# Rotary attention: values and softmax sums from one product, sums moved to their rows by two products per sequence

## The edit

The matrix that the exponentials are multiplied by now holds a member's values in its 8 columns of a block and ones in the 8 columns of its neighbour (member ^ 1), so one product gives values and sums. Even members add into the first half of bank PV and odd members into the second, and each half has values in the rows of its own members and sums in the rows beside them. Per sequence, two products with a permutation (sum_of) bring the sums to the rows of their values, ScalarE copies them, and the rest follows: reciprocals at members 2 and 3 instead of 1 and 2, four multiplications instead of two, and four products with Wu (by_parity, zeros in the foreign rows) instead of two. The products with Wu move to member 0 of the sequence after next, the last but one to after the loop. The buffer of sums and that of the normalised rows are doubled. For the last sequence VectorE read bank PV directly; now ScalarE copies the bank first.

```diff
         units = self.UNITS
-        self.zeroed, self.padded, self.keys_ready = g("zeroed", 1), g("padded", 1), g("keys", self.QG)
+        self.zeroed, self.padded, self.keys_ready = g("zeroed", 2), g("padded", 1), g("keys", self.QG)
         self.masked, self.v_placed, self.pv_ready = g("masked", units), g("v_placed", units), g("pv", units)
         self.scored, self.max_ready = g("scored", units), g("max", units)
...
         self.rescored, self.exp_ready = g("rescored", 2 * units), g("exp", 2 * units)
         self.sums_out, self.inverted = g("share", SEQS), g("inverted", self.PIECES * SEQS)
+        self.spread, self.spread_out = g("spread", SEQS), g("spread_out", SEQS - 1)
         self.normalised, self.out_ready = g("normalised", 2 * SEQS), g("out", 2 * SEQS)
         self.biased, self.done = g("biased", self.QG), g("done", SEQS)
...
         self.pads = a.take(4 * P)
         self.pad = [[self.pads[:, (2 * v + t) * P:(2 * v + t + 1) * P] for t in range(2)] for v in range(2)]
-        self.sums, self.inv, self.oT = a.take(2 * SEQ), a.take(SEQ), a.take(SEQ)
+        self.sums, self.oT = ([a.take(2 * SEQ) for _ in range(2)] for _ in range(2))
+        self.den, self.inv = a.take(SEQ), a.take(SEQ)
         self.end = [(self.done, 1), (self.biased, 1)]
...
     def result(self, s, t):
-        bank = self.SCORES if s == SEQS - 1 and t else self.BACK
+        bank = self.SCORES + t if s == SEQS - 1 else self.BACK
         return self.half_of(self.c.bank(bank)[:, SEQ:], t)
+
+    def parity(self, t, odd):
+
+        return t[:, odd * SEQ:(odd + 1) * SEQ]
     def piece(self, t, i):
...
         def turn_max(u):
-            if u and u % self.MEMBERS == 0 and u >= 2 * self.MEMBERS:
-
-                pe.wait_ge(self.done.sem, self.done.at(0, u // self.MEMBERS - 2))
+            s, member = divmod(u, self.MEMBERS)
+            if s and member == 2:
+
+                pe.wait_ge(self.spread_out.sem, self.spread_out.at(0, s - 1))
             pe.wait_ge(self.max_ready.sem, self.max_ready.at(0, u))
             for t in range(2):
...
             pe.wait_ge(self.v_placed.sem, self.v_placed.at(0, u))
             pe.wait_ge(self.exp_ready.sem, self.exp_ready.at(0, 2 * u + 1))
-            ones = w["ones_of"][:, member * self.BLOCK:(member + 1) * self.BLOCK]
             for k in range(2):
-                for at in range(2):
-                    for block in range(self.BLOCKS):
-                        i = pe.matmul(c.bank(self.PV)[self.rows(block), at * SEQ:(at + 1) * SEQ],
-                                      ones if at else self.Vm[s % 2][:, k, member, self.rows(block)],
-                                      self.PT[u % 2][block][:, k * SEQ:(k + 1) * SEQ],
-                                      start=member == 0 and k == 0 and at == 0,
-                                      stop=member == self.MEMBERS - 1 and k == 1 and at == 1)
+                for block in range(self.BLOCKS):
+                    i = pe.matmul(self.parity(c.bank(self.PV), member % 2)[self.rows(block)],
+                                  self.Vm[s % 2][:, k, member, self.rows(block)],
+                                  self.PT[u % 2][block][:, k * SEQ:(k + 1) * SEQ],
+                                  start=member == 0 and k == 0, stop=member == self.MEMBERS - 1 and k == 1)
             i.then_inc(self.pv_ready.sem, 1)
+
+        def spread(s):
+            pe.wait_ge(self.sums_out.sem, self.sums_out.at(0, s))
+            for odd in range(2):
+                i = pe.matmul(c.bank(self.BACK)[:, SEQ:], w["sum_of"][:, odd * P:(odd + 1) * P],
+                              self.parity(self.sums[s % 2], odd), start=not odd, stop=odd == 1)
+            i.then_inc(self.spread.sem, 1)
         def results(s):
             for t in range(2):
                 pe.wait_ge(self.normalised.sem, self.normalised.at(0, 2 * s + t))
-                pe.matmul(self.result(s, t), self.half_of(self.oT, t), w["WuT"],
-                          start=True, stop=True).then_inc(self.out_ready.sem, 1)
+                for odd in range(2):
+                    i = pe.matmul(self.result(s, t), self.half_of(self.oT[odd], t),
+                                  w["WuT"][:, odd * P:(odd + 1) * P], start=not odd, stop=odd == 1)
+                i.then_inc(self.out_ready.sem, 1)
         pe.wait_ge(self.halves_ready.sem, self.halves_ready.at(0, 2))
...
                 scores(u + 1)
             scores_again(u, 0)
-            if u >= 2 * self.MEMBERS - 1 and u % self.MEMBERS == self.MEMBERS - 1:
-                results(u // self.MEMBERS - 1)
+            s, member = divmod(u, self.MEMBERS)
+            if s > 1 and member == 0:
+                results(s - 2)
+            if s and member == 1:
+                spread(s - 1)
             if u:
                 values(u - 1)
             scores_again(u, 1)
+        results(SEQS - 2)
         values(self.UNITS - 1)
+        pe.wait_ge(self.done.sem, self.done.at(0, SEQS - 2))
+        spread(SEQS - 1)
         results(SEQS - 1)
...
         def take_sums(s):
-            act.wait_ge(self.normalised.sem, self.normalised.ago(0, 2 * s + 1, 2))
+            act.wait_ge(self.normalised.sem, self.normalised.ago(0, 2 * s + 1, 4))
             act.wait_ge(self.pv_ready.sem, self.pv_ready.at(0, (s + 1) * self.MEMBERS - 1))
-            act.activation(self.sums, c.bank(self.PV), ACT.Copy).then_inc(self.sums_out.sem, 1)
+            act.activation(self.sums[s % 2], c.bank(self.PV), ACT.Copy).then_inc(self.sums_out.sem, 1)
+
+        def take_spread(s):
+            act.wait_ge(self.inverted.sem, self.inverted.ago(0, self.PIECES * (s + 1) - 1, self.PIECES))
+            act.wait_ge(self.spread.sem, self.spread.at(0, s))
+            act.activation(self.den, c.bank(self.BACK)[:, SEQ:], ACT.Copy).then_inc(self.spread_out.sem, 1)
         for u in range(self.UNITS):
...
             if u and u % self.MEMBERS == 0:
                 take_sums(u // self.MEMBERS - 1)
+            if u > self.MEMBERS and u % self.MEMBERS == 1:
+                take_spread(u // self.MEMBERS - 1)
             exp(u, 1)
+        take_sums(SEQS - 1)
     def x_of(self, t, n):
...
         for Vm in self.Vm:
             i = pool.memset(Vm.rearrange("p k i c -> p (k i c)"), 0.0)
+        i.then_inc(self.zeroed.sem, 1)
+        pool.wait_ge(self.zeroed.sem, self.zeroed.at(0, 0))
+        for Vm in self.Vm:
+            for member in range(self.MEMBERS):
+                beside = member ^ 1
+                for k in range(2):
+                    i = pool.memset(Vm[:, k, member, :].rearrange("p (j x) -> p j x", x=self.BLOCK)
+                                    [:, :, beside * self.DIM:(beside + 1) * self.DIM], 1.0)
         i.then_inc(self.zeroed.sem, 1)
...
         def normalise(s):
             pool.wait_ge(self.out_ready.sem, self.out_ready.ago(0, 2 * s + 1, 2))
-            pool.wait_ge(self.inverted.sem, self.inverted.at(0, self.PIECES * (s + 1) - 1))
             for t in range(2):
-                pool.tensor_tensor(self.half_of(self.oT, t), self.half_of(self.sums, t), self.half_of(self.inv, t),
-                                   ALU.mult).then_inc(self.normalised.sem, 1)
+                pool.wait_ge(self.inverted.sem, self.inverted.at(0, self.PIECES * s + 2 * t + 1))
+                for odd in range(2):
+                    i = pool.tensor_tensor(self.half_of(self.oT[odd], t),
+                                           self.half_of(self.parity(self.sums[s % 2], odd), t),
+                                           self.half_of(self.inv, t), ALU.mult)
+                i.then_inc(self.normalised.sem, 1)
         def bias(n):
...
             if i == 0:
                 dve.wait_ge(self.normalised.sem, self.normalised.ago(0, 2 * s + 1, 2))
-            dve.wait_ge(self.sums_out.sem, self.sums_out.at(0, s))
-            dve.reciprocal(self.piece(self.inv, i), self.piece(self.sums[:, SEQ:], i)).then_inc(self.inverted.sem, 1)
+            dve.wait_ge(self.spread_out.sem, self.spread_out.at(0, s))
+            dve.reciprocal(self.piece(self.inv, i), self.piece(self.den, i)).then_inc(self.inverted.sem, 1)
         def add(s):
...
             dve.wait_ge(self.scored.sem, self.scored.at(0, u))
             maximum(u, 0)
-            if s > 1 and member == 0:
+            if s > 1 and member == 1:
                 add(s - 2)
             maximum(u, 1)
-            if s and member in (1, 2):
-                inverse(s - 1, 2 * member - 2)
+            if s and member in (2, 3):
+                inverse(s - 1, 2 * member - 4)
             shift(u)
-            if s and member in (1, 2):
-                inverse(s - 1, 2 * member - 1)
+            if s and member in (2, 3):
+                inverse(s - 1, 2 * member - 3)
         s = SEQS - 1
         add(s - 1)
-        dve.wait_ge(self.pv_ready.sem, self.pv_ready.at(0))
+        dve.wait_ge(self.spread.sem, self.spread.at(0, s))
         for t in range(2):
             for i in (2 * t, 2 * t + 1):
```

(21 more changed lines are left out.)

## The computation

```python
SEQLEN, K, HEADS = 256, 128, 16
q = rope(x @ Wq.T); k = rope(x @ Wk.T); v = x @ Wv.T
q, k, v = (z.reshape(b, t, h, s).transpose(0, 2, 1, 3) for z in (q, k, v))   # h = 16 heads, s = 8
dot = jnp.einsum('bhqd,bhkd->bhqk', q, k) / jnp.sqrt(jnp.float32(s))
att = jax.nn.softmax(dot, axis=-1)
out = jnp.einsum('bhqk,bhkd->bhqd', att, v)
out = out.transpose(0, 2, 1, 3).reshape(b, t, h * s)
return out @ Wu.T + bu
```

## The kernel as it stood

| what | value |
|---|---|
| timed runs, median (lowest to highest) | 1067.06 us (975.53 to 1083.9) |
| the profiled execution | 978.49 us, span of its slowest core 976.7 us |
| span of the other cores | 966.4 to 976.3 us |
| granted TensorE clock, mean by core | 0.946 to 0.958 |
| TensorE busy over the span | 860.3 us (88%) |
| VectorE, ScalarE, GpSimd busy | 663.5, 539.2, 340.6 us |
| rotary attention, from its first projection to the last addition | 812.3 to 921.3 us |
| the shift of a unit on VectorE (line 2873), mean of one | 0.42 us |
| TensorE busy there, 833.6 to 907.5 us | 73.90 of 73.90 us, clock 1.00 |

### One profiled run, no edit

How to read it: one execution, slowest core, us unless ns; L and a number is a source line. 1 busy time by engine, 2 the same in 40 slices (tenths; PEclk the granted TensorE clock), 3 DMA queues, 4 the chain that set the end, 5 groups by cost and what they waited for, 6 DMA issues and landing times.

```text
span 976.7 us, 14320 instructions; the slowest of 8 cores (966.4 to 976.7 us)
## 1 busy us (share of the span) xinstructions
PE 860.3 (88%) x4854; PEld 599.1 (61%) x4854; DVE 663.5 (68%) x1524; ACT 539.2 (55%) x1204; POOL 340.6 (35%) x493
## 2 busy tenths in 40 slices
PE   5999779999999988999888888768888998999888
PEld 3666557667667665666566663334446895666577
DVE  4777588888888846777563576789895426565332
ACT  2566568888888853566432327768671243444233
POOL 1354433443443431454421030468682306011120
PEclk9999889999999988999999999699999799999799
DMA  9200001000000000000000000000004000000000
GB/s 267 83 1 2 1 0 34 33 1 34 33 33 33 1 1 1 0 1 1 1 1 1 1 1 1 0 1 0 1 1 173 1 1 1 1 2 2 1 0 23
DMA packets 6552, 18.89 MB, mean 19 GB/s; under 512 B 336, under 2 KB 4688, under 8 KB 6352
## 3 DMA queue, kind: packets, MB, share of 16 engines
q1 hardware_dynamic: 6480, 17.98, 5.6%
HBM read 17.46 MB, written 0.52 MB: 18 GB/s over the span
## 4 chain that ended last, share of the span: by engine, by line
PE 52%; POOL 13%; issue 13%; DVE 10%; ACT 10%; DMA 1%; POOLq 0%; DVEq 0%; ACTq 0%
POOL residual L445 8%; PE banks L724 6%; PE banks L733 4%; PE banks L2698 3%; PE banks L2712 3%; PE banks L1814 3%; POOL norm L244 2%; ACT L762 2%; PE banks L2298 2%; PE banks L2306 2%; PE banks L2675 2%; PE banks L1805 2%; ACT arena L814 2%; PE banks L2346 2%; PE banks L1037 1%
## 5 line engine op out<-in xcount | busy, mean ns | idle before, releaser
L445 POOL TENSOR_TENSOR residual<-residual,arena 128x512 f32<-128x512 f32 x64 | 81.9, 1284 | 117.2 <-ACT arena L431 71.9
L2011 POOL TENSOR_TENSOR arena<-arena 128x512 f32<-128x512 f32 x64 | 80.0, 1278 | 64.9 <-ACT arena L1959 37.0
L393 PEld LDWEIGHTS banks<-arena 128*128 128x128 f32 x512 | 66.4, 191 | 33.6 <-DVE arena L520 21.6
L2117 DVE TENSOR_TENSOR_SCAN arena<-arena,banks 128x512 f32<-128x512 f32 x64 | 75.4, 1211 | 9.1 <-PE banks L1805 8.4
L422 ACT ACTIVATE arena<-arena 128x512 f32<-128x512 f32 x64 | 40.4, 631 | 66.4 <-DVE arena L506 66.4
L506 DVE TENSOR_SCALAR arena<-banks,w_l_ffn 128x512 f32<-128x512 f32 x64 | 48.0, 750 | 41.1 <-PE banks L384 41.0
L851 POOL TENSOR_TENSOR arena<-arena 128x128 f32<-128x128 f32 x64 | 30.3, 483 | 124.7 <-ACT arena L809 112.1
L431 ACT ACTIVATE arena<-banks,arena 128x128 f32<-128x128 f32 x256 | 71.9, 364 | 1.6 <-PE banks L393 1.6
L393 PE MATMUL banks<-arena 128*128 128x128 f32 x512 | 67.6, 276 | 3.6 <-DVE arena L520 3.6
L383 PE MATMUL banks<-arena 128*128 128x512 f32 x128 | 67.9, 613 | 0.0
L724 PE MATMUL banks<-arena 128*128 128x256 f32 x256 | 66.7, 396 | 1.2 <-ACT arena L796 1.2
(11 more groups left out here) (322 smaller groups left out, 2046.7 us busy)
## 6 DMA issues: line engine op xcount, KB each, us to landing
arena<-in_l_blocks SPq DMA_DIRECT2D x8, 774.5 KB, 4.4
arena<-in_l_experts SPq DMA_DIRECT2D x1, 4096.0 KB, 14.4
arena<-in_l_experts SPq DMA_DIRECT2D x1, 1920.0 KB, 15.3
w_l_attn<-in_l_attn SPq DMA_DIRECT2D x1, 772.0 KB, 16.5
w_l_ffn<-in_l_ffn SPq DMA_DIRECT2D x1, 769.0 KB, 16.0
arena<-in_l_experts SPq DMA_DIRECT2D x1, 768.0 KB, 9.1
w_l_attn<-in_l_attn SPq DMA_DIRECT2D x1, 712.0 KB, 13.7
residual<-in_x SPq DMA_DIRECT2D x1, 512.0 KB, 5.6
```

The source lines that it names most:

```text
L393: i = pe.matmul(c.bank(self.DOWN[n])[:, k * P:(k + 1) * P], self.act[b][:, k * P:(k + 1) * P], self.weights[e][:, 2 * P:3 * P], start=True ...
L445: pool.tensor_tensor(self.x(n), self.x(n), self.y[self.buffer(e, n)], ALU.add).then_inc(self.done.sem, 1)
L2011: pool.tensor_tensor(self.hc[k % 4], self.h[k % 4], self.C[n % 2], ALU.mult).then_inc(self.hc_ready.sem, 1)
L2117: dve.tensor_tensor_scan(self.h[k % 4], self.a[k % 8], c.bank(self.BU[m]), 0.0, ALU.mult, ALU.add).then_inc(self.h_ready.sem, 1)
```

## Forecast, written ahead of the run

The prediction took TensorE's in-order chain in rotary attention as the bound. From 976.5 us it summed -6 (products), +5.4 (GpSimd waits), +2 (clock) and +1.3 (tail) to about 979 us, range 971 to 987.

## On the chip

New time over old: 1.036, so slower.

The changed kernel takes 1.036 times as long as the kernel before, with a 95% interval of 1.026 to 1.045. Its ten timed executions have a median of 1015.82 us (1009.70 to 1064.21); the ten of the kernel before beside them have 1002.47 us (975.14 to 1083.90).

What follows compares the result with a forecast made beforehand.

Steps and rivals of the forecast that it cites:

- halved products, less the new ones: TensorE in rotary attention: halved value products save 7.5 us over 15 units; new spread and result products leave about 6 us.
- two waits for GpSimd: Scores of units 8 and 12: TensorE waits about 2.7 us each for GpSimd's multiplications and mask, 5.4 us in all.
- clock behind the waits: TensorE at the two holes: waits of that length may also lower the clock; 2 us allowed.
- tail after the last turned maximum, the work: Stage's tail: loses 1.9 us of values, gains a copy, a spread and two more multiplications; about 1.3 us longer.
- tail, the clock: Stage's tail: clock noted as averaging 0.79 where TensorE waits; no separate term for a further fall there.
- only 0.5 us of the 0.93 us per unit would count: Plain units: second half of the second scores also waits for the exponentials, so halving values gains 0.5 us of 0.93.
- the later reciprocals would put GpSimd's multiplications and mask between the turned maximum and the scores of units 8 and 12: GpSimd's order: normalise, ahead of mask(8) and mask(12), waits for the last reciprocal; about 2.7 us, twice.
- 2 us would do for the clock: TensorE in rotary attention: holes of about 2.7 us may lower the clock; 2 us allowed in the sum.
- the halved products only give time: Value products in rotary attention: halving them entered the sum as a gain, 7.5 us over 15 units.
- the extra memsets fit into GpSimd's wait: Start of the stage: the extra memsets fit into GpSimd's 5 us wait, with no term in the sum.

## Looking back

### Why the prediction was wrong

I forecast no change of note, 979 us in a range from 971 to 987, and the kernel became 3.6% slower, about 1011 us by the same measure (976.5 times 1.036). The main cause is TensorE's clock. The change lets TensorE wait twice for GpSimd, the clock falls to half behind each wait, and with half of the value products it stays down for longer: 17.0 us on every core, where I had put 2. All in all, on every core the layer takes about 17.5 us more; on the cores that also fall to half clock at its start, another 13 to 17 us; and the slowest of eight cores counts, which in the profiled execution was such a core (138.5 us for the layer instead of 107 to 109).

From the first turned maximum to the end of the last product with Wu, a core that does not fall at the start of the layer takes 18.2 us more (93.3 to 111.5); what lies before that stretch is 0.4 us shorter. The 18.2 us come from:

| part | forecast, us | measured, us | read from |
|---|---|---|---|
| halved products, less the new ones | -6.2 | -4.6 | 80.89 to 76.25 with the multiplications moved behind the mask |
| two waits for GpSimd | +5.4 | +4.8 | 76.25 to 81.03 with the waits kept and filled |
| clock behind the waits | +2 | +14.4 | 81.03 to 95.48 when nothing fills them |
| tail after the last turned maximum, the work | +1.3 | +1.0 | 12.43 to 13.47 with the waits kept and filled |
| tail, the clock | 0 | +2.6 | 13.47 to 16.02 when nothing fills them |

- **That only 0.5 us of the 0.93 us per unit would count** (half of 16 value products, recorded as 32 passes) was right: plain units went from 5.35 to 4.83 us, and the second half of the second scores starts 0.1 us after the exponentials end. The spread adds 0.71 us to its unit and the products with Wu 0.73 to theirs; I had 0.6 and 0.75. The net of all was smaller than forecast, 4.6 us for 6.2, in part since the forecast of -6.2 includes the last unit, which the table counts in the tail.
- **That the later reciprocals would put GpSimd's multiplications and mask between the turned maximum and the scores of units 8 and 12** was right, in place, number and size: 2.58 us where I had 2.7. With only the reciprocals moved in the old kernel, the layer took 14 us more on every core.
- **That 2 us would do for the clock** is the step that failed. I had seen that it may fall in such a hole and gave it one number for both, with no row for how long it stays down. It cost 14.4 us behind the two waits and 2.6 in the tail, and another 13 to 17 us on the two cores that fell at the start, for which the sum had no term. Behind each hole TensorE ran at 1.2 GHz for about 15 us, and that costs 7.2 us a hole. With 22 passes on the identity put into each hole, and the wait as long as before, the clock stayed up and all of the 14.4 us came back. The Trainium skill, "TensorE: Matmul & The Clock Gate", section "HAM oscillation — how this bites in real kernels", tells of a kernel in which TensorE waits some 3 to 5 us for transfers between its groups of products and pays for a fall of the clock after every wait. The trace agrees that each wait is paid anew, and here one of 2.58 us was enough: 10.60 and then 9.49 us, and again 10.60 and 9.61, for units of 4.8 to 5.6 us.
- **That the halved products only give time** was not even a question in the sum. With the old number of products and the same holes (2.65 us), the clock cost 3.2 us a hole and not 7.2, and the unit after was at its old 5.35 us. With the halved products, cores that fell at unit 1 stayed at half clock for five to eight units of about 8.2 us. With GpSimd's multiplications moved behind the mask and every value product issued twice, the two cores that fell there were back after one unit. So with fewer value products the clock stays down for longer, at a time when TensorE is recorded as busy without a break (63.00 of 63.00 us at a clock of 0.50); what it is in those products that counts is not shown.
- **The tail** was right in its work, 1.0 us for 1.3 with the waits filled; in the changed kernel part of its products ran at half clock, 2.6 us more. That fall does not hang on the two waits: with GpSimd's multiplications moved behind the mask, and no hole left, the tail still took 16.0 to 18.2 us on the six cores that had not fallen earlier. On four cores of the kernel before the clock fell in the tail as well (13.7 to 14.0 us instead of 12.43).
- **That the extra memsets fit into GpSimd's wait** holds: from the first projection to the first turned maximum core 4 takes 13.7 us, and 14.1 before.

One thing stays open. The fall at unit 1 was seen on 8 of 32 cores in four traces with the changed products, single or doubled, and on none of 24 in three traces with the old ones; yet up to the fall TensorE's instructions are the same in both; the first halved product comes after it. Whether the old kernel is spared by its order or by luck is not shown, and so neither is whether the change causes that fall; what the change does to its length is.

### What to carry to other kernels

When a change delays a producer, follow the in-order queue of the engine that consumes it: here a reciprocal moved one unit later held up a mask that stood behind it on GpSimd, and with it TensorE. Price a hole of TensorE by what follows it as well as by its length, and look up how fast the kernel's own products bring the clock back: the same 2.6 us hole cost 5.9 us in all with the old number of products and 9.6 us with half of the value products. A saved product that ends in a wait for another engine is worth little, and it can be worth less than nothing; if it is taken out, move the late work behind what the next unit needs, or keep TensorE going through the wait. Here neither made the change pay. With the multiplications moved behind the mask, six cores took 106.0 to 107.9 us for the layer, where the kernel before takes 107.0 to 108.7, but two took 130; with the waits filled, six took 107.8 to 108.3.

### What the runs showed of the hardware that was not expected

- A core can stay at 1.2 GHz for over 60 us while TensorE is recorded as fully busy: 63.00 us of 63.00 at a granted clock of 0.50, with products that use 32 rows or 32 columns of the array. The products' own times agree with that clock: 8 second scores take 2.08 us there and 1.13 elsewhere. With eight more value products in each unit, cores that fell at the same place were back at 1.00 after some 8 us. The Trainium skill, "TensorE: Matmul & The Clock Gate", section "Seeing it yourself", tells of the clock gate being seen stuck at a quarter rate for over 50 us, next to a warning that the trace's records of it are unreliable. Here the rate is a half and the length is alike, but how long it lasted changed with the number of products.
- Cores of one chip with the same instructions differ: in each of four traces, of four kernels with the changed products, two of eight cores fell at unit 1, and which two changed from trace to trace (2 and 6; 2 and 4; 4 and 6; 0 and 7).
- A wait of TensorE of 2.58 to 2.65 us was enough for the lower clock on every core: at all 32 such waits, two on each of eight cores with the changed kernel and with the reciprocals moved in the old one, the 16 passes behind it took 1.26 to 2.09 us instead of 1.15, and the passes after them ran at half clock.
